# Issue order on SyncE: the third pair's query stack ahead of the first shifts, in an attention kernel on eight cores

## The edit

The three calls of `stack(3, part)` move one line up: SyncE issues the third pair's six stack DMAs ahead of `shifts(0)`, and not between `shifts(0)` and `shifts(1)`. Nothing else is changed.

```diff
                 for part in range(3):
                     stack(2, part)
-                shifts(0)
                 for part in range(3):
                     stack(3, part)
+                shifts(0)
                 for g in range(1, KVH):
                     shifts(g)
                     if g == 1:
```

## The program it belongs to

```python
h = jnp.concatenate([_L0_tok_ref(...), txt], axis=1)         # 8 x 320 x 512
h = h + _L0_attn_ref(_layernorm(h, axis=-1), Wq, Wk, Wv, Wo, bo)
h = h + _L0_ffn_ref(_layernorm(h, axis=-1), w_gate, w_up, w_down)

# _L0_attn_ref
q = (x @ Wq.T).reshape(batch, seq, 32, 16).transpose(0, 2, 1, 3)
k = (x @ Wk.T).reshape(batch, seq, 8, 16).transpose(0, 2, 1, 3)
...
scores = scale * jnp.einsum('bhqd,bhkd->bhqk', q, k)
weights = jax.nn.softmax(scores.astype(jnp.float32), axis=-1)
attn = jnp.einsum('bhqk,bhkd->bhqd', weights, v)
```

## Where the time went without the edit

| | before |
|---|---|
| median of the runs | 185.05 us (184.48 to 186.03) |
| profiled execution: its time, its span on the slowest core | 185.52 us, 183.7 us |
| spans of the eight cores | 180.1 to 183.7 us |
| busy: PE, DVE, ACT, POOL | 134.7, 132.3, 125.4, 61.4 us |
| chain that ended last | PE 38%, DVE 34%, ACT 9%, issue 6%, DMA 5% |
| of it, DMA work<-attention_weights (the shifts) | 3% |
| DMA, stack of pair 4: work<-quantised_weights, six of 80 KB | 2.9 us from issue to landing (median) |
| DMA, stacks of pairs 2 and 3 and of the keys: work<-work, 18 of 80 KB | 7.1 us from issue to landing (median) |
| DMA, output weights: attention_weights<-wo, one of 1024 KB | 6.6 us from issue to landing |

### Profiler output for the unedited kernel

The page is one execution under the profiler, slowest core; times in us unless marked ns, Lnnn a source line. Parts: engine busy times, 40 slices in busy tenths (PEclk is TensorE's granted clock), DMA queues, the critical chain, the costliest instruction groups (busy, mean ns, idle before and its releaser), DMA issues.

```text
span 183.7 us, 3626 instructions; the slowest of 8 cores (180.1 to 183.7 us)
## 1 busy us (share of the span) xinstructions
PE 134.7 (73%) x1400; PEld 76.5 (42%) x1400; DVE 132.3 (72%) x261; ACT 125.4 (68%) x252; POOL 61.4 (33%) x68
## 2 busy tenths in 40 slices
PE   0004002756899899599599989998999999899970
PEld 0003001746898676283224334332434344354440
DVE  1999999999353669966348778648996749887730
ACT  3999999996764558688467887871771256788400
POOL 2002089999944204401270000019911325101000
PEclk9999999995559999999969999999999999999996
DMA  5999999200499999236701000000000000000030
GB/s 143 257 326 334 338 345 341 86 4 4 127 258 304 307 349 176 61 87 123 238 5 30 1 7 1 1 0 5 0 0 0 0 4 0 0 0 4 0 114 29
DMA packets 7458, 20.24 MB, mean 110 GB/s; under 512 B 1106, under 2 KB 4434, under 8 KB 5650
## 3 DMA queue, kind: packets, MB, share of 16 engines
q1 hardware_dynamic: 7442, 20.02, 36.6%
HBM read 17.22 MB, written 0.66 MB: 97 GB/s over the span
## 4 chain that ended last, share of the span: by engine, by line
PE 38%; DVE 34%; ACT 9%; issue 6%; DMA 5%; POOL 5%; SPq 1%; DVEq 0%; POOLq 0%; ACTq 0%
DVE quantised_weights L1289 7%; PE banks L589 4%; PE banks L533 4%; PE banks L623 4%; DVE work L300 4%; PE banks L567 4%; POOL work L1102 4%; DMA work<-attention_weights 3%; PE banks L719 3%; PE banks L740 3%; DVE maxima L1360 2%; PE banks L466 2%; PE banks L723 2%; DMA quantised_weights<-params 2%; PE banks L497 2%
## 5 line engine op out<-in xcount | busy, mean ns | idle before, releaser
L1360 DVE TENSOR_REDUCE maxima<-banks 128x2 f32<-128x640 f32 x40 | 32.4, 818 | 13.5 <-PE banks L533 13.0
L966 ACT ACTIVATE raw_weights<-banks 128x320 f32<-128x320 f32 x40 | 16.0, 438 | 11.1 <-PE banks L567 7.1
L1132 POOL TENSOR_SCALAR quantised_weights<-raw_weights,inverse_weight_scales 128x2048 int16<-128x2048 f32 x4 | 10.7, 2682 | 27.8 <-DVE inverse_weight_scales L1279 27.8
L966 ACT ACTIVATE work<-banks 128x320 f32<-128x320 f32 x40 | 16.7, 440 | 3.6 <-PE banks L567 2.0
L835 ACT ACTIVATE quantised_weights<-raw_weights 128x2048 bf16<-128x2048 f32 x8 | 15.2, 1897 | 1.8 <-DMA raw_weights<-w_up 1.8
L1114 POOL TENSOR_SCALAR quantised_weights<-raw_weights,inverse_weight_scales 128x2048 int16<-128x2048 f32 x4 | 7.9, 1973 | 23.4 <-DMA work<-quantised_weights 11.1
L567 PE MATMUL banks<-work 98*128 98x320 bf16 x48 | 13.7, 309 | 2.3 <-DMA work<-attention_weights 1.7
L719 PE MATMUL banks<-quantised_weights,raw_weights 128*128 128x512 bf16 x64 | 14.6, 379 | 0.6 <-DVE work L1467 0.5
L449 PE MATMUL banks<-work 128*32 128x16 f32 x576 | 11.0, 209 | 5.4 <-POOL work L1102 2.7
L300 DVE TENSOR_TENSOR work<-work,banks 128x768 f32<-128x768 f32 x16 | 14.0, 940 | 0.0
L466 PE MATMUL banks<-quantised_weights,attention_weights 128*128 128x128 f32 (+2 forms) x72 | 14.0, 345 | 0.0
(11 more groups left out here) (246 smaller groups left out, 316.1 us busy)
## 6 DMA issues: line engine op xcount, KB each, us to landing
raw_weights<-w_gate SPq DMA_DIRECT2D x4, 1024.0 KB, 12.8
raw_weights<-w_up SPq DMA_DIRECT2D x4, 1024.0 KB, 22.5
raw_weights<-w_down SPq DMA_DIRECT2D x4, 1024.0 KB, 15.3
work<-work SPq DMA_DIRECT2D x18, 80.0 KB, 7.1
attention_weights<-wq SPq DMA_DIRECT2D x1, 1024.0 KB, 18.5
attention_weights<-wo SPq DMA_DIRECT2D x1, 1024.0 KB, 6.6
quantised_weights<-spreads SPq DMA_DIRECT2D x1, 720.0 KB, 9.7
out<-raw_weights SPq DMA_DIRECT2D x2, 256.0 KB
```

The lines of the kernel that those rows point to most:

```text
L966: A(dst, bank[h][:, 0:SEQ], ACT.Exp).then_inc(s_e, 1)
L1132: g.tensor_scalar(q_piece[2][r].bitcast(I16), raw_slot[r], inv[:, 2:3], 1.0, ALU.mult, ALU.mult).then_inc(s_w1[2], 1)
L1360: v.reduce_max(mx[:, 2 * r:2 * r + 2], ps[:, k:k + 2, 0:SEQ], axis=AX.X).then_inc(s_mr, 1)
```

## Measured

The kernel now needs 0.65% more time.

The changed kernel takes 186.79 us (median of 19 runs, 185.44 to 188.34 us), the kernel before 185.79 us in runs beside it. The ratio is 1.0065 with an interval of 1.0044 to 1.0086: about 1.2 us slower, where a slowdown of 0.2 us was predicted (185.2 us, worked out from the 185.05 us of the three earlier runs). The ratio, like the averages over runs further down, leaves out executions in the chip's slower state, so it is not quite that of the two medians.

The account below looks back on a forecast made before the run. The prediction took the attention chain, passing twice through a shift DMA, as the bound. Later first shifts (+0.4 us) and the freed SyncE (-0.2 us) summed to +0.2 us: 185.2 us, range 184.1 to 186.9 us.

Parts of the forecast that it names:

- the first shifts would still be issued when they were: On SyncE, idle from 68.46 to 73.20 us: six stack issues from 69.05 us end at about 72.9 to 73.2 us.
- they would land later by 0 to 1 us, most likely 0.4 us: First shifts queue behind 480 KB of stack, whose last DMA lands at 75.3 us: 0 to 1 us delay, likeliest 0.4.
- all that follows merely moves with it: After the first shifts, everything, the output weights too, moves with their delay, likeliest 0.4 us.
- the freed SyncE is worth about 0.2 us: At the second shifts, the first half could go about 0.2 us earlier, fourth stack and output weights by as much.
- The way named as the strongest to be slower: Queue still full of second stack: first shifts land 4.15 us after issue, not 1.83; 187.2 us; over 1% slower: chance 0.16.

## Review

### Why the prediction missed: the delay of the first shifts was mis-sized, and the slowest core decides

Main cause of the measured outcome: the third pair's stack (six DMAs of 80 KB) joins DMA engines that are still full of the down weights and the earlier stacks, so the two small DMAs of the first shifts (2.5 KB each) land later, with TensorE waiting: in the profiled execution the scores that need them started 0.87 us later on the average core and 2.6 us later on the worst. When the first group's scores did not wait for the shifts, the changed order was 1.1% faster than the old one under the same edit, not 0.65% slower; when 1,024 KB of the down weights were moved behind the shifts, the changed order took 0.9988 times the time before (0.9951 to 1.0025) instead of 1.0065 times.

- That the first shifts would still be issued when they were, SyncE having been idle from 68.5 to 73.2 us: right, 73.11 us after against 73.14 us before on the mean core.
- That they would land later by 0 to 1 us, most likely 0.4 us: this step failed. It took the last stack DMA to land 2.9 us after its issue, as in an empty queue. That was the fourth pair's figure; the same profile before gave 7.1 us as the median of the keys and the second and third pairs' stacks. The profile after has these at 7.8 us, and on the slowest core the DMA engines busy until past 77 us, where the estimate had them done by 75.3 us. Measured in the profiled execution: 0.87 us on average, 2.6 us at worst. The likeliest figure also came from the rows of one core, while the metric is the slowest of eight that differ in backlog: over the runs the average core lost 0.6 us, the slowest 1.1 us.
- That all that follows merely moves with it: wrong in two places. Behind the wait TensorE ran more often at a granted clock of 0.50 for some microseconds; the stretch up to the third group is 9.6 to 9.7 us long on cores without that and 10.8 to 12.1 us with it, and six cores had it, not four (+0.59 us on average). Against that, the wait for the third group's shifts, which sit behind the output weights, shrank (-0.83 us): TensorE came to it 1.5 us later after the first shifts were ready, the output weights went out only 0.7 us later.
- That the freed SyncE is worth about 0.2 us: too little as a potential. Without the wait for the first shifts, the output weights went out 0.8 us sooner after the first shifts were ready and the early order gained 1.1%. In the change as made that gain did not come, since the second shifts were late as well: they were ready 6.6 us after the first on the mean core, against 5.5 us before.
- The way named as the strongest to be slower, that the queue is still full and the shifts take 4.15 us to land, for 187.2 us, is the mechanism that the slowest core shows (4.43 us); the mean core's delay is a third of that core's.

That the bytes and not the place in SyncE's queue matter was seen with the first shifts on ScalarE's queue: on the core with the longest backlog the scores still started 5.35 us after the shifts were ready. How much of the loss is the late landing and how much the lower clock behind it was not tried apart.

### What to carry to other kernels

In this kernel a small transfer on the critical path waited for what the DMA engines still held when it was issued. So look at their share in the microseconds ahead before filling an idle stretch of an issuing engine with bulk transfers. Read that on all cores and not only the slowest: here the core whose engines stayed full longest became the slowest. And follow the chain to the next wait: here part of the delay was made up at a later wait (0.83 us), and removing one wait in the old order lengthened the next.

### What the runs showed of the hardware

Small transfers on another issuing engine's queue were held up about as long as on the loaded one (5.35 us against 5.50 us from ready to first use on the worst core). Two small DMAs issued by ScalarE occupied it for 1.9 to 2.0 us, against 1.7 us on SyncE. After TensorE had done nothing for 3.9 us its granted clock was 0.50 from 78 to 84 us, and eight equal matmuls took 1.92 us there and 1.05 us at 1.00; after waits of 1.3 us in the kernel before, it fell to 0.50 on four cores and stayed at 1.00 on four. Within one execution of the same program the DMA engines' share from 74 to 76 us ranged from 0.08 to 1.21 between cores, and the first scores came 2.9 to 5.5 us after the shifts were ready.
